# VectorE forms the low half of PV at the end of its odd slot

## What was changed

In the loop over the slots of VectorE, the call of `attn_low` moves from behind the clipped tiles to behind the scales, the magnitudes and the splits of the weight blocks, and ahead of the sums of tiles. The work itself is the same.

```diff
                 for t in tiles_rounded(s - 1):
                     if by_dve(t):
                         clip_tile(t)
-                if s >= 5 and s % 2 == 1:
-                    attn_low((s - 5) // 2)
                 if s == MEAN_SLOT + 1:
                     finish_scale(0)
                 for c, kind, half in slot_units.get(s, []):
...
                     v_magnitudes()
                 for job in peaks_at.get(s - 1, []):
                     split_lo(job)
+                if s >= 5 and s % 2 == 1:
+                    attn_low((s - 5) // 2)
                 for n in tiles_of.get(s, []):
                     if n // NTILE % 2 == 0 and abs_by_dve(n // (2 * NTILE) * NTILE + n % NTILE):
                         sum_tile(n)
```

## The computation

```python
qh, kh, vh = heads(layernorm(x) @ Wq.T), heads(ctx @ Wk.T), heads(ctx @ Wv.T)
attn = softmax(where(causal, qh @ kh.T / 8, min))     # per batch and head
x = x + tanh(g) * ((attn @ vh) @ Wout.T)              # "PV" is attn @ vh
...
wq1 = clip(round(w1 * scale), -1, 1)                  # scale = 1 / mean |w1|
```

## The kernel as it stood

| | before |
|---|---|
| median of 3 runs | 470.27 us (470.21 to 474.28) |
| profiled execution, its own time | 470.94 us |
| its span | 469.1 us |
| TensorE (PE) busy | 432.8 us, 92% |
| VectorE (DVE) busy | 291.7 us, 62% |
| ScalarE (ACT) busy | 258.6 us, 55% |
| GpSimd (POOL) busy | 149.4 us, 32% |
| busy in 132:200 us: PE, DVE, POOL | 56.34, 63.06, 45.75 of 68 us |
| `attn_low`, L1014 | 16 times, median 631 ns |
| idle of VectorE before it, on ScalarE's high half | 15.9 us in 6 times |

### Its profile

How to read it: one execution, slowest core, us unless ns; L and a number is a source line. 1 busy time by engine, 2 the same in 40 slices (tenths; PEclk the granted TensorE clock), 3 DMA queues, 4 the chain that set the end, 5 groups by cost and what they waited for, 6 DMA issues and landing times.

```text
span 469.1 us, 8059 instructions
## 1 busy us (share of the span) xinstructions
PE 432.8 (92%) x2948; PEld 265.5 (57%) x2948; DVE 291.7 (62%) x590; ACT 258.6 (55%) x583; POOL 149.4 (32%) x145
## 2 busy tenths in 40 slices
PE   4849999999988798798999999999998999999996
PEld 2736657676756474655556665445443466655553
DVE  1697895869798989852224825788787683222222
ACT  1844889776567667876177864687667540000000
POOL 1220112111466575830000020678658760000000
PEclk9978999999999999998999999999999999999999
DMA  8981599993387677788189723559997992001101
GB/s 217 236 300 45 195 319 340 332 356 123 119 305 265 255 241 236 249 322 331 70 291 306 254 72 112 184 167 247 211 209 212 261 168 77 35 35 38 53 36 38
DMA packets 51808, 92.19 MB, mean 197 GB/s; under 512 B 29720, under 2 KB 31768, under 8 KB 51640
## 3 DMA queue, kind: packets, MB, share of 16 engines
q1 hardware_dynamic: 51768, 91.67, 62.4%
HBM read 81.82 MB, written 3.28 MB: 181 GB/s over the span
## 4 chain that ended last, share of the span: by engine, by line
PE 54%; DVE 13%; POOL 10%; issue 9%; DMA 8%; ACT 3%; SPq 2%; POOLq 0%; ACTq 0%; DVEq 0%
PE pair L1249 21%; PE pair L1458 19%; POOL region_i L557 7%; PE pair L1421 4%; DMA region_w<-x_tok 3%; DMA stage<-w 3%; PE pair L1281 2%; POOL region_q L593 2%; PE bank L1336 2%; DMA region_h<-region_c 1%; ACT region_aw L782 1%; POOL region_i L577 1%; DVE h_part L1128 1%; DVE region_w L962 1%; PE pair L1275 1%
## 5 line engine op out<-in xcount | busy, mean ns | idle before, releaser
L1421 PE MATMUL pair<-region_w,region_q 128*128 128x512 fp8e4 (+1 forms) x448 | 88.1, 379 | 1.8 <-ACT region_aw L782 1.8
L557 POOL TENSOR_SCALAR region_i<-stage,wtot 128x1024 int16<-128x1024 f32 x64 | 74.6, 1175 | 45.7 <-DVE region_w L962 26.4
L1249 PE MATMUL pair<-region_x,region_w 128*128 128x400 f16 x384 | 70.4, 335 | 2.5 <-DVE region_w L890 2.4
L1249 PE MATMUL pair<-region_aw 128*128 128x400 f16 x384 | 68.5, 338 | 0.7 <-ACT region_h L655 0.7
L593 POOL TENSOR_TENSOR region_q<-region_q,srcp 100x400 f32<-100x400 f32 x32 | 31.7, 989 | 110.8 <-DVE srcp L1022 110.8
L1421 PEld LDWEIGHTS pair<-region_w,region_q 128*128 128x128 bf16 (+1 forms) x448 | 38.8, 98 | 47.8 <-ACT region_aw L782 2.9
L1249 PEld LDWEIGHTS pair<-region_x,region_w 128*128 128x128 f16 x384 | 36.1, 98 | 31.6 <-issue 6.1
L1249 PEld LDWEIGHTS pair<-region_aw 128*128 128x128 f16 x384 | 37.7, 99 | 28.2 <-issue 2.7
L678 ACT ACTIVATE region_i<-stage 128x1024 bf16<-128x1024 f32 x45 | 47.8, 1062 | 7.5 <-DMA stage<-w 5.6
L1217 DVE TENSOR_TENSOR region_q<-pair,region_q 128x384 f32<-128x384 f32 (+1 forms) x16 | 9.2, 574 | 60.4 <-PE pair L1458 58.2
L1458 PE MATMUL pair<-region_aw,region_w 128*128 128x416 bf16 x256 | 45.2, 339 | 0.0
(11 more groups left out here) (166 smaller groups left out, 632.5 us busy)
## 6 DMA issues: line engine op xcount, KB each, us to landing
stage<-w SPq DMA_DIRECT2D x120, 512.0 KB, 4.9
region_w<-wq SPq DMA_DIRECT2D x8, 512.0 KB, 4.3
region_w<-wout SPq DMA_DIRECT2D x8, 512.0 KB, 3.8
region_x<-x_t SPq DMA_DIRECT2D x4, 800.0 KB, 7.4
region_w<-x_tok SPq DMA_DIRECT2D x8, 384.0 KB, 13.5
region_w<-wkv SPq DMA_DIRECT2D x8, 256.0 KB, 4.7
out_t<-region_q SPq DMA_DIRECT2D x8, 208.0 KB, 1.9
out_t<-region_q SPq DMA_DIRECT2D x8, 192.0 KB, 1.9
```

The lines of the kernel that those rows point to most:

```text
L557: nc.gpsimd.tensor_scalar(wint[:, int_slot(t), :], stage_tile(n), wtot[:, p // 2, 2:3], 0.0, ALU.mult, ALU.add).then_inc(w_int, 1)
L1249: last = nc.tensor.matmul(out, wk[a], xk[b], start=(k == first and n == 0), stop=(k == final and n == 2))
L1421: last = nc.tensor.matmul(out[g * REST:g * REST + w, :], x, w1_q[:, j:j + 4, kk, :], start=(kk == 0), stop=(kk == KC - 1))
```

## Timing with the edit

New time over old: 1.0067, so slower.

| | before | after |
|---|---|---|
| median | 470.26 us (12 runs, 469.15 to 474.28) | 473.55 us (12 runs, 471.98 to 476.98) |
| ratio, after to before | | 1.0067, 95% interval 1.0043 to 1.0091 |
| span of the profiled execution | 469.1 us | 471.9 us |
| TensorE, VectorE, GpSimd busy | 432.8, 291.7, 149.4 us | 434.6, 292.1, 151.7 us |

The kernel became slower by 0.67%, which is 3.2 us (2.0 to 4.3 us). The page of the changed kernel, its first part: busy time, share of the span and instructions of each engine.

What follows compares the result with a forecast made beforehand. From 132 to 200 us, when VectorE reaches the minima of the next even slot was taken to count. Six slots at 0.54 us made 3.2 us, cut to about 2.1 us: 472.4 us, range 469.8 to 474.3 us.

Steps and rivals of the forecast that it cites:

- one slot of the six: Slots 15, 17, 21, 23, 25 and 27: each was to lose 0.54 us, 3.2 us in all; slot 19 about neutral.
- the third of the sum that was written off: Of the 3.2 us for six slots, some should go into DMA waits and TensorE's slack, leaving about 2.1 us.
- The held slots: Slots 17, 21, 23, 25: diagonal or split still ends with GpSimd's tiles, so the moved low half adds 0.54 us each.
- The early slots: Attention up to about 130 us: TensorE busy throughout, VectorE ahead, so order inside a VectorE slot should cost nothing.
- The late release of bank 7: TensorE's next PV after slot 17: bank 7 released 0.9 us later, mostly inside a later 1.07 us wait.
- Slot 15 and the scale of w1: Slot 15: 0.54 us lost to a fixed wait for V's projection; little credit for dropping 1.70 us before the w1 scale.
- The way to no loss: An operation asked for 0.54 us earlier slips ahead of a GpSimd tile, saving over 1 us each; kernel about 469.5 us.

## Afterwards

### Why the prediction was right, and what it mis-sized

The prediction was a slowdown of about 2.1 us to 472.4 us, with a range of 469.8 to 474.3 us. The kernel went from 470.26 to 473.55 us, slower by 3.2 us (2.0 to 4.3 us). Direction, place and main mechanism were right. Wrong were one slot of the six, which gained a little instead of losing 0.54 us, and the third of the sum that was written off; the two errors have opposite signs, so part of the nearness of 472.4 us is luck.

The main cause of the outcome: from slot 15 on, the low half of PV (0.54 us of VectorE's time) stood ahead of something that VectorE had to wait for anyway: in slots 17 and 21, and less cleanly in 23, a diagonal of a weight block that was held until GpSimd's rounding of w1 tiles ended, in slot 15 TensorE's projection of V, in slot 25 ScalarE's high half of a weight block. Time ahead of such a wait is free; behind it, it delays the minima of the scores with which VectorE begins the next even slot, then the softmax, and in the end TensorE. Two runs show it, which formed the low half for 16 of its 400 columns, so that it took 0.23 us instead of 0.63 us. At the old place the kernel took 469.96 us, within 0.3% of the kernel before (ratio 0.9993, 0.9972 to 1.0013), and the diagonal behind it in slot 17 became longer by just the 0.40 us saved (2.37 against 1.97 us). At the new place the kernel took 470.16 us, against 473.55 us with the full length there.

Point by point (the slots are the 32 steps of the attention; each even one begins with VectorE's minima of the scores, and each PV of TensorE takes two):

- **The held slots.** The prediction was that in slots 17, 21, 23 and 25 the diagonal or split would end with GpSimd's tiles whether it began 0.54 us earlier or not, and that each of them would cost 0.54 us. With the move in 17, 21 and 25 alone the minima behind each came 0.55, 0.56 and 0.54 us later, and the kernel took 472.81 us beside 470.99 us (ratio 1.0027, 1.0002 to 1.0053). Slot 23 cost about 0.6 us. In slot 25 the reason was another one than the prediction gave: the split began as late as before, after a wait of 0.56 us for ScalarE, and its hold did not grow (3.41 us in both kernels).
- **The early slots.** The prediction was that the order is free before 130 us. With the move in slots 5 to 13 alone the ratio was 1.0001 (0.9979 to 1.0023), with the move from slot 15 on alone 1.0096 (1.0071 to 1.0121). The changed kernel's trace is 2.4 us late at slot 14, but a kernel whose early slots were unchanged was 1.7 us late there too (120.22 against 118.50 us): so much differs between executions, with VectorE's waits for loads (3.29 and 2.98 us for one tile of w1 in these two, ahead of slot 12). A reader of the two traces alone would have put most of the loss in the wrong place.
- **The late release of bank 7.** The prediction was a wait of 0.9 us of TensorE in slot 18, until the low half lets go of the PSUM bank of the next PV, mostly inside a wait of 1.07 us that it had anyway. The wait came, at 0.93 us, and the later one fell to 0.63 us. That such waits are next to free was shown with the short low half at the new place: TensorE waited 2.1 us in 4 times for it, against 2.2 us in 4 times with the full length, and the ratio to the kernel before was 0.9992 (0.9971 to 1.0013).
- **Slot 15 and the scale of w1.** The prediction was a cost of 0.54 us in slot 15, for a fixed wait for V's projection, and little credit for no longer waiting 1.70 us there before the scale of w1 is formed. Both held: the first minimum of slot 16 came 0.19 us ahead of TensorE's PV of that slot, where it had come 0.74 us ahead. VectorE's wait moved to the copies of V behind it: they waited 1.56 and 1.05 us for TensorE's projection, 2.61 us in all, where before 1.70 us stood ahead of the low half and 0.88 us between the copies. GpSimd began its first tiles right after its softmax step instead of 2.03 us later, and then waited longer, as these rows of the changed kernel's GpSimd show:

```profile
122.67 3.31 POOL L557 TENSOR_SCALAR region_i<-stage,wtot 128x1024 int16<-128x1024 f32 x3
132.29 1.21 POOL L593 TENSOR_TENSOR region_q<-region_q,srcp 100x400 f32<-100x400 f32 x1 [6.31 <-DVE srcp L1022]
```

  Before, that idle time was 4.28 us. The two microseconds gained are given back in one wait, as GpSimd takes its tiles slot by slot.
- **The way to no loss.** The prediction named operations that slip in ahead of a tile. In the profiled execution of the changed kernel this happened in slot 19 (its diagonal took 0.26 us, a split 1.28 us instead of 2.14 us, and a GpSimd tile beside them 3.02 us) and that slot took 11.26 us instead of 12.88 us. But with the same order in that slot two other kernels took 12.58 and 12.68 us, and with the old order two took 11.76 and 11.77 us. So it depends on when a load lands there. Only in slot 27 was it regular: there the prediction had a loss of 0.54 us, and the slot gained 0.21 us, as the split slipped in (1.27 us instead of 1.49 us).
- **The term that was mis-sized.** The sum was 3.2 us for six slots, of which a third, 1.1 us, was written off as likely to vanish in waits for loads and slack of TensorE, which left 2.1 us. The slots did add up to less, 2.6 us, because of slot 27. But no run shows the write-off. From TensorE's PV of slot 16 to VectorE's minima of slot 28, without the stretch of slot 19 that scatters, the kernel before and the one with only slots 5 to 13 moved took 57.68 and 57.99 us, the changed kernel and the one with only the slots from 15 on moved 60.46 and 60.52 us: 2.7 us more. From there to the end it was 269.6 and 268.8 us against 268.9 and 269.8 us: what had been lost was not won back, as far as a scatter of 1 us or more lets one see. The measured loss, 3.2 us (2.0 to 4.3 us), has its middle above the 2.6 us.

What stays open: whether the loss is 2.6 us or more. The moves in slots 17, 21, 25 and in 15, 19, 23, 27 alone cost 0.27% and 0.10%, each with an interval about 0.25% to 0.3% to either side; with all of them together it was 0.96% (0.71% to 1.21%), from four executions. By the difference of the medians it was 1.8, 1.2 and 3.6 us. The times are too scattered to say whether the two groups add. Part of the scatter goes together with TensorE's granted clock: with slots 15, 19, 23 and 27 alone the fastest execution took 469.42 us at a mean granted clock of 0.982, and the one with the lowest clock, 0.967, took 473.63 us. Whether the change itself moves the clock was not isolated.

### What to carry to other kernels

An operation that stands right ahead of a held one, or of a wait, is free, and it stops being free when it is moved behind it: before work is reordered on an engine, look for the operation in its slot whose duration is longer than its plain one (1.97 against 0.25 us here) and ask on which side of it the work will lie. A wait that a change adds is not yet its cost; give the same wait to a kernel without the suspected delay (here a shorter operation at the new place) and see whether the time moves. And a lag between two traces that begins ahead of the changed code, or differs between kernels with the same code there, is scatter of that execution; distances from slot to slot, compared over several kernels, repeated to 0.03 us where no load was awaited.

### What the runs showed of the hardware that was not expected

GpSimd's tiles that follow each other without a wait kept VectorE's operation out over their ends too. In slot 17 of the changed kernel the diagonal began at 140.60 us, inside the first of three tiles of 1.10 us, and ended only with the third, 2.5 us after its start. The diagonal took as long in all four kernels that have this order there (2.51 or 2.52 us). The hold was not always to the end of such a row. Slot 25 of the changed kernel, VectorE and GpSimd:

```profile
190.01 3.41 DVE L890 SCALAR_TENSOR_TENSOR region_aw<-region_w,ws,region_aw 128x1024 f16<-128x1024 f32 x1 [0.56 <-ACT region_aw L644]
```

```profile
192.39 2.03 POOL L557 TENSOR_SCALAR region_i<-stage,wtot 128x1024 int16<-128x1024 f32 x1
```

The split began inside GpSimd's softmax step, was held for two tiles and ended at 193.4 us, and the third tile, begun at 192.39 us, took 2.03 us instead of 1.10 us. Which of the two engines goes first at the border of two tiles was not isolated here.
